# Attention between two mixture-of-experts layers: the layer-norm applies and the late finish move from VectorE to GpSimd

## Chip, cores and metric

One core of one Trainium2 chip. The metric is device microseconds of one execution, the median of several runs. The engines are TensorE (PE, with its weight loads as PEld), VectorE (DVE), ScalarE (ACT), GpSimd (POOL) and SyncE (SP).

## The reference

The input x has 4 x 1024 tokens of 128 features, all float32. Three layers follow each other:

```
x = x + 0.5 * ffn(layernorm(x))
x = x + cosformer(layernorm(x))
x = x + 0.5 * ffn(layernorm(x))

ffn(y):   w = softmax(y @ gate_w.T + expert_bias); the two largest of 8, divided by their sum
          out = sum over the two experts of w_e * (gelu(y @ w_up[e].T) @ w_down[e].T)
          return layernorm(out) + y
cosformer(y): q, k = relu(...), v for 16 heads of 64, each q and k times cos and sin of the position
          S += k v, z += k over the positions; num = q S, den = max(q z, 1e-6); (num / den) @ Wo + bo
```

layernorm subtracts the mean and divides by sqrt(variance + 1e-5); it has no weights.

## The kernel before

The tokens stand in 32 tiles of 128, four to a block, eight blocks. x_tok holds the residual stream in SBUF. The first FFN routes each token to two experts: it scatters rows by indirect DMAs into a table in HBM, loads pairs of tiles, and gathers the results back by indirect DMAs. Then comes the attention, then the second FFN.

The first FFN does not finish all of its blocks. Blocks 4 to 7 (late ones; EARLY is 4) are gathered, combined, normalized and added during attention blocks 0 to 4, and their first layer norm is made there, just before the attention needs it. In the same way the attention's output of block n - 1 is normalized during block n for the second FFN, and in blocks 6 and 7 the scatters of the second FFN's first half already go out.

The attention loops over 8 blocks n and 8 head pairs hp: 64 steps, s = 8 n + hp. Each engine has its own program, written out by hand in the order of its queue; semaphores join them. The causal sum is made by chunks of 128 positions: scores inside a chunk, a running state between chunks. Every product is made of three float16 products of a high and a low part, so each operand is split: ScalarE makes the high part, VectorE or GpSimd the low part. In one step:

- TensorE (step_body, L1034): scores (L1043), state products, the next step's q, k and v projections, then the output in two parts: probs times v, for which it waits for probs_lo, and q times state, for which it waits for q_lo and s_lo. It waits for k_lo before the state products.
- VectorE (step_body, L1252): scores times decay (L1257, two instructions), four running states (L1270), probs_lo (L1274), then what `beside` (L1295) puts into this step, then the key features (L1232, two), the low part of the output (L1241), the division (L1285, L1288, L1290), and k_lo (L1237).
- ScalarE: the high parts (L1153, L1164, L1173, and L1201, L1202 for the state's s_hi), ReLU of q and k (L1147).
- GpSimd (attention_pool, L1352): q_lo (L1376), s_lo (L1379, L1380, which wait for s_hi), trig_q for the next step (L1358, two), and then what stands behind it in this step: add_bias at hp 0 (L1364), ln_power at hp 1 and 4 (L419), one gather issue in each step of blocks 0 to 3 (L665), finish_power at hp 1 (L672), two scatter issues in the steps of the last blocks (L636).

`beside(n, hp)` holds the work that the change touches. At hp 0 combine(late), at hp 1 ln_stats(1, n - 1), at hp 2 ln_apply(1, n - 1) (L426, four tensor_scalar of 128x128, x minus mean, times the inverse deviation), at hp 3 finish_apply(late) (L705, four such on zt, and L710, x_tok += zt over 128x512), at hp 4 ln_stats(0, late), which waits for the sum of hp 3 (fin_x), at hp 6 ln_apply(0, late). hp 2 has its work in blocks 1 to 7, the late ones (hp 0, 3, 4 and 6) in blocks 1 to 4; blocks 5 and 6 hold pieces of the second FFN's gating and routing too. LN_ORDER is the one order in which all these layer norms share their small buffers (st6, mv, rstdh, xn_new); turn(r, n) is a place in it.

What reads xn_new: TensorE transposes it at the end of step 4 (1, n - 1) or 7 (0, late), ScalarE copies it, and ln_split (L460) takes its low part on VectorE at the end of step 5.

Of the kernel before, what the change touches and what calls it, by code (L numbers as in the profile page):

```python
# [26 lines left out]
NBLK = NTOK // BLK  # L27
# [72 lines left out]
def build(nc, d):  # L100

    with ExitStack() as ctx:
# [300 lines left out]

        def ln_stats(v, r, n):

            for t in range(TPB):
                i = nc.vector.bn_stats(st6[:, t, :], tile_of(x_tok, n, t))
            i.then_inc(ln_read, 1)
            v.wait_ge(ln_read, turn(r, n) + 1)
            for t in range(TPB):  # L410
                i = nc.vector.bn_aggr(mv[:, t, :], st6[:, t, :])
            i.then_inc(ln_mean, 1)
            v.wait_ge(ln_mean, turn(r, n) + 1)
            nc.vector.tensor_scalar(var4[:], mv[:, :, 1], LN_EPS, 4.0, ALU.add, ALU.mult).then_inc(ln_var, 1)
# [3 lines left out]
            g.wait_ge(ln_var, turn(r, n) + 1)  # L418
            nc.gpsimd.tensor_tensor(rstdh[:], var4[:], minus_half[:, 0:TPB], ALU.pow).then_inc(ln_rstd, 1)  # L419

        def ln_apply(v, r, n):

            v.wait_ge(ln_rstd, turn(r, n) + 1)
            v.wait_ge(ln_hi, turn(r, n) + 1)
            for t in range(TPB):
                i = nc.vector.tensor_scalar(xn_new[:, t, :], tile_of(x_tok, n, t), mv[:, t, 0:1], rstdh[:, t:t + 1],  # L426
                                            ALU.subtract, ALU.mult)
            i.then_inc(ln_norm, 1)

# [267 lines left out]
            v.wait_ge(f["fin_ag"], q + 1)  # L697
            nc.vector.tensor_scalar(fvar4[:], fmv[:, :, 1], LN_EPS, 4.0, ALU.add, ALU.mult).then_inc(f["fin_var"], 1)

        def finish_apply(v, q):  # L700

            tiles = slice((q % 8) * TPB, (q % 8 + 1) * TPB)
            v.wait_ge(f["fin_rstd"], q + 1)
            for t in range(TPB):
                i = nc.vector.tensor_scalar(zt[:, t, :], zt[:, t, :], fmv[:, t, 0:1], frstdh[:, t:t + 1],  # L705
                                            ALU.subtract, ALU.mult)
            i.then_inc(f["fin_z"], 1)
            v.wait_ge(f["fin_z"], q + 1)
            v.wait_ge(f["x_sum"], q // 4 + 1)
            nc.vector.tensor_tensor(x_tok[:, tiles, :], x_tok[:, tiles, :], zt[:], ALU.add).then_inc(f["fin_x"], 1)  # L710

        def spread(p, lag):

# [104 lines left out]
        def ffn_dve(v, k):  # L818

            def copy_in(G):  # L820
                v.wait_ge(f["x_tr"], G + 1)
                if G > 1:
                    v.wait_ge(f["up_done"], G - 1)
                nc.vector.tensor_copy(xs_T[G % 2], ps_x).then_inc(f["x_copied"], 1)

            def low(G):
                v.wait_ge(f["hi_act"], G + 1)
                nc.vector.scalar_tensor_tensor(h_lo[G % 4], h32[G % 2], s_h[:, 0:1], h_hi[G % 4], ALU.mult, ALU.subtract  # L828
                                               ).then_inc(f["lo_done"], 1)

            def take_y(G):
                v.wait_ge(f["down_done"], G + 1)
                if G > 2:
                    v.wait_ge(out_ys[G % 3], 16 * (G // 3))
                nc.vector.tensor_copy(y_sb[G % 3].rearrange("p s f -> p (s f)"), ps_y[G % 2]).then_inc(f["y_used"], 1)

            for i in (2 * k, 2 * k + 1):
                copy_in(NPAIR * i)
                copy_in(NPAIR * i + 1)
                for p in range(PAIRS_AND_MORE if i % 2 else NPAIR + 2):  # L840
                    G, q = NPAIR * i + p, 4 * (i - 1)
                    if 2 <= p < NPAIR + 2:
                        take_y(G - 2)
                    if p < NPAIR - 2:
                        copy_in(G + 2)
                    if p < NPAIR:
                        low(G)
                    if k and i % 2 == 0:
                        if p == 0:
                            v.wait_ge(a["att_x"], NBLK)  # L850
                            ln_stats(v, 1, NBLK - 1)
                        if p == 1:
                            ln_apply(v, 1, NBLK - 1)
                        if p == 4:
                            ln_split(v, NBLK - 1)
                            gate_logits(v, 1, NBLK - 1)
                            gating(v, 3, 0)
                        if 6 <= p < 9:
                            for j in range(3 * (p - 6) + 1, 3 * (p - 6) + 4):
                                gating(v, 3, j)  # L860
                        if p == 10:
                            route(v, 3)
                    if i % 2 and spread(p, 9):
                        b = (p - 9) // 4
                        finish_apply(v, q + b)
                        if k == 0:
                            v.wait_ge(f["fin_x"], q + b + 1)
                            ln_stats(v, 0, b)
                    if i % 2 and spread(p, 6):
                        combine(v, q + (p - 6) // 4)  # L870
                    if i % 2 and k == 0 and spread(p, 12):
                        ln_apply(v, 0, (p - 12) // 4)
                    if i % 2 and k == 0 and spread(p, 15):
                        ln_low(v, (p - 15) // 4)
            if k:
                for q in range(NBLK + EARLY, 2 * NBLK):
                    combine(v, q)
                    finish_apply(v, q)

        def ffn_pool(g, k):  # L880

# [342 lines left out]
        def attention_dve(v):  # L1224
# [127 lines left out]
        def attention_pool(g):  # L1352
# [16 lines left out]
            for b in range(B):  # L1369
                for u in range(UPB):  # L1370
                    n = b * UPB + u
                    for hp in range(NHP):
                        s = NHP * n + hp

                        g.wait_ge(a["q_hi_done"], s + 1)
                        nc.gpsimd.tensor_tensor(q_lo, arena_a[:, 0:2 * BLK], q_hi, ALU.subtract  # L1376
                                                ).then_inc(a["q_lo_done"], 1)
                        g.wait_ge(a["s_hi_done"], s + 1)
                        nc.gpsimd.tensor_tensor(s_lo[:, 0:2 * VZ], run_of(u, hp), s_hi[:, 0:2 * VZ], ALU.subtract)  # L1379
                        nc.gpsimd.tensor_tensor(s_lo[:, 2 * VZ:], s_pref, s_hi[:, 2 * VZ:], ALU.subtract  # L1380
                                                ).then_inc(a["s_lo_done"], 1)
# [296 lines left out]
```

## Time and profile before

| what | value |
|---|---|
| time, median of three runs | 1271.87 us (1268.58 to 1273.34) |
| the profiled execution, its own time | 1269.24 us |
| its span, first to last instruction | 1267.4 us |
| TensorE matmul busy | 923.7 us, 73% |
| VectorE busy | 1011.6 us, 80%, 2109 instructions |
| ScalarE busy | 709.3 us, 56% |
| GpSimd busy | 768.1 us, 61%, 635 instructions |
| granted TensorE clock, mean | 0.939 |

The attention runs from about 287 to 1010 us of the span. A share of busy time is an average over stages with different limits; an instruction's time includes what it waits for once it has been started, for instance for a port.

### The profile page before, as it was taken

The numbers are of one execution on the slowest core, as the hardware profiler recorded it, in microseconds if no ns is written. First come the engines' busy times: TensorE is split into PE (matmuls) and PEld (weight loads), VectorE is DVE, ScalarE is ACT, GpSimd is POOL, SyncE is SP. The second block draws the span as 40 slices with busy tenths as digits, with TensorE's granted clock in tenths as the row PEclk, the third lists the DMA queues.
The fourth block names the chain that finished last, engine by engine and source line by source line (L and its number), as shares of the span: only waits on it lengthen the run. The fifth ranks groups of instructions, "written<-read, shape, count | busy, mean of one in ns | idle before, by whom it ended". The sixth has DMA issues, their size and how long they took to land.

```text
span 1267.4 us, 32918 instructions
## 1 busy us (share of the span) xinstructions
PE 923.7 (73%) x12872; PEld 746.4 (59%) x12872; DVE 1011.6 (80%) x2109; ACT 709.3 (56%) x1014; POOL 768.1 (61%) x635
## 2 busy tenths in 40 slices
PE   3303988879987877878878987877988878849800
PEld 2303978766765655656656666655766657748700
DVE  7887777987889899889899888898888758538933
ACT  2112767657765755755655775755767546636600
POOL 2187737717768658658656565547887821767264
PEclk9999999999999999999999899999999879979955
DMA  9322424310000000000000000000000012334231
GB/s 335 125 110 77 141 75 116 99 39 6 11 6 8 8 6 8 8 6 8 8 6 2 2 2 1 3 1 14 17 12 14 20 54 70 95 98 121 75 91 51
DMA packets 69508, 61.77 MB, mean 49 GB/s; under 512 B 8304, under 2 KB 60016, under 8 KB 69104
## 3 DMA queue, kind: packets, MB, share of 16 engines
q1 hardware_dynamic: 60448, 42.64, 11.0%
q0 software_dynamic: 8192, 16.79, 4.1%
q8 instruction: 109, 1.79, 0.6%
q14 instruction: 39, 0.32, 0.1%
q10 hardware_dynamic: 720, 0.23, 0.1%
HBM read 30.80 MB, written 28.84 MB: 47 GB/s over the span
## 4 chain that ended last, share of the span: by engine, by line
DVE 25%; PE 24%; POOL 22%; issue 16%; ACT 10%; DMA 2%; DVEq 0%; POOLq 0%; SPq 0%; ACTq 0%
POOL xs L636 8%; POOL arena_a L1376 5%; DVE arena_a L1232 4%; PE bank L1043 3%; ACT arena_c L1153 3%; DVE arena_c L828 3%; PE bank L967 3%; POOL arena_a L1358 3%; DVE arena_b L1274 3%; POOL arena_b L665 2%; DVE xn_new L426 2%; PE bank L969 2%; PE bank L968 2%; POOL arena_c L1380 2%; ACT arena_b L1153 2%
## 5 line engine op out<-in xcount | busy, mean ns | idle before, releaser
L636 POOL DMA_INDIRECT xs<-xhl,slot_idx x128 | 155.1, 1211 | 97.4 <-issue 57.2
L803 ACT ACTIVATE arena_c<-bank,s_pre 128x1024 f32<-128x1024 f32 x92 | 102.4, 1113 | 163.2 <-PE bank L744 157.9
L1376 POOL TENSOR_TENSOR arena_a<-arena_a 128x1024 f16<-128x1024 f32 x64 | 139.6, 2181 | 54.2 <-ACT arena_a L1153 53.7
L1358 POOL TENSOR_TENSOR arena_a<-arena_b,trig_rows 128x512 f32<-128x512 f32 x128 | 160.2, 1272 | 6.8 <-issue 6.8
L1153 ACT ACTIVATE arena_c<-arena_a 128x1024 f16<-128x1024 f32 x64 | 67.6, 1057 | 162.7 <-DVE arena_a L1232 162.7
L757 PE MATMUL bank<-wdn_hi,arena_c 128*128 x736 | 131.1, 222 | 32.1 <-DVE arena_c L828 32.1
L665 POOL DMA_INDIRECT arena_b<-ys,slot_idx x96 | 108.7, 1132 | 66.3 <-DMA ys<-arena_b 38.7
L828 DVE SCALAR_TENSOR_TENSOR arena_c<-arena_c,s_h 128x1024 f16<-128x1024 f32 x92 | 125.0, 1359 | 22.1 <-ACT arena_c L808 20.3
L758 PE MATMUL bank<-wdn_hi,arena_c 128*128 x736 | 131.1, 222 | 0.0
L759 PE MATMUL bank<-wdn_lo,arena_c 128*128 x736 | 130.9, 222 | 0.0
L1153 ACT ACTIVATE arena_b<-arena_b 128x512 f16<-128x512 f32 x128 | 80.0, 625 | 62.1 <-DVE arena_b L1257 62.1
L1257 DVE TENSOR_TENSOR arena_b<-bank,decay 128x512 f32<-128x512 f32 x128 | 82.4, 686 | 38.2 <-PE bank L1043 37.6
L1274 DVE TENSOR_TENSOR arena_b<-arena_b 128x1024 f16<-128x1024 f32 x64 | 94.6, 1478 | 18.4 <-ACT arena_b L1153 18.3
L1379 POOL TENSOR_TENSOR arena_c<-arena_c 128x130 f16<-128x130 f32 x64 | 35.5, 554 | 120.9 <-ACT arena_c L1202 120.8
L808 ACT ACTIVATE arena_c<-arena_c,s_h 128x1024 f16<-128x1024 f32 x92 | 105.7, 1148 | 3.0
L742 PE MATMUL bank<-arena_b,wup_hi 128*128 128x256 f16 x368 | 103.2, 280 | 0.9 <-issue 0.2
L744 PE MATMUL bank<-arena_b,wup_lo 128*128 128x256 f16 x368 | 103.1, 280 | 0.0
L743 PE MATMUL bank<-arena_b,wup_hi 128*128 128x256 f16 x368 | 103.1, 280 | 0.0
L967 PE MATMUL bank<-wo_hi,arena_c 128*128 128x128 f16 x256 | 49.7, 229 | 65.6 <-DVE arena_c L1241 65.6
L1147 ACT ACTIVATE arena_b<-bank,bq_kept 128x512 f32<-128x512 f32 x128 | 87.3, 683 | 14.3 <-PE bank L969 13.8
L1232 DVE SCALAR_TENSOR_TENSOR arena_a<-bank,trig_cols 128x512 f32<-128x512 f32 x128 | 82.2, 682 | 15.2 <-PE bank L969 14.4
L757 PEld LDWEIGHTS bank<-wdn_hi,arena_c 128*128 128x128 f16 x736 | 73.2, 100 | 35.3 <-issue 34.2
(227 smaller groups left out, 3707.5 us busy)
## 6 DMA issues: line engine op xcount, KB each, us to landing
arena_b<-xs SPq DMA_DIRECT2D x92, 128.0 KB
ys<-arena_b SPq DMA_DIRECT2D x92, 128.0 KB
xs<-arena_c SPq DMA_DIRECT2D x2, 3072.0 KB, 18.1
arena_a<-in_w_up SPq DMA_DIRECT2D x1, 2048.0 KB, 13.8
arena_b<-in_w_down SPq DMA_DIRECT2D x1, 2048.0 KB, 14.4
xs<-xhl,slot_idx POOLq DMA_INDIRECT x128, 2.3
out_x<-x_tok SPq DMA_DIRECT2D x8, 256.0 KB, 2.7
arena_b<-ys,slot_idx POOLq DMA_INDIRECT x96
```

Of the source, the lines that this page charges most:

```text
L636: nc.gpsimd.indirect_dma_start(d["xs"][half], bass.IndirectOffsetOnAxis(slot_idx[:, half, choice, t:t + 1], axis=0), xhl[:, half, t, :], N ...
L665: nc.gpsimd.indirect_dma_start(rows_of(q)[:, t, choice, :], None, d["ys"][half], bass.IndirectOffsetOnAxis(slot_idx[:, half, choice, at:at ...
L757: nc.tensor.matmul(dst, hi, w_hi, start=(c + s == 0), stop=False, skip_group_check=True)
L758: nc.tensor.matmul(dst, lo, w_hi, start=False, stop=False, skip_group_check=True)
L759: i = nc.tensor.matmul(dst, hi, w_lo, start=False, stop=(c + s == CH), skip_group_check=True)
L808: nc.scalar.activation(h_hi[G % 4], h32[G % 2], ACT.Copy, scale=s_h[:, 0:1]).then_inc(f["hi_act"], 1)
L828: nc.vector.scalar_tensor_tensor(h_lo[G % 4], h32[G % 2], s_h[:, 0:1], h_hi[G % 4], ALU.mult, ALU.subtract).then_inc(f["lo_done"], 1)
L1153: nc.scalar.activation(dst, src, ACT.Copy, scale=scale).then_inc(done, 1)
L1232: i = nc.vector.scalar_tensor_tensor(to[:, :, g, :], keys, 0.0, trig, ALU.max, ALU.mult)
L1274: nc.vector.tensor_tensor(probs_lo, probs, probs_hi, ALU.subtract).then_inc(a["probs_lo_done"], 1)
L1358: i = nc.gpsimd.tensor_tensor(q_trig[h], q_relu[h], trig_rows[:, bass.ds(u * BLK, BLK)], ALU.mult)
L1376: nc.gpsimd.tensor_tensor(q_lo, arena_a[:, 0:2 * BLK], q_hi, ALU.subtract).then_inc(a["q_lo_done"], 1)
```

## The change

ln_apply and finish_apply take the engine as an argument. In the attention VectorE's `beside` no longer calls them; GpSimd does, behind its gather issue and ahead of its scatters. The calls in the FFN and in its tails stay on VectorE. Two waits are added: ln_stats waits until the apply before it has read mv, and ln_apply waits until ln_split has read xn_new, which VectorE's own order had ensured.

```
 def ln_stats(v, r, n):
+    if turn(r, n):
+        v.wait_ge(ln_norm, turn(r, n))
     for t in range(TPB):
...
-def ln_apply(v, r, n):
-    v.wait_ge(ln_rstd, turn(r, n) + 1)
-    v.wait_ge(ln_hi, turn(r, n) + 1)
+def ln_apply(eng, ops, r, n):
+    eng.wait_ge(ln_rstd, turn(r, n) + 1)
+    eng.wait_ge(ln_hi, turn(r, n) + 1)
+    eng.wait_ge(xhl_lo, 2 + len([at for at, _ in LN_ORDER[:turn(r, n)] if at]))
     for t in range(TPB):
-        i = nc.vector.tensor_scalar(xn_new[:, t, :], tile_of(x_tok, n, t), mv[:, t, 0:1], rstdh[:, t:t + 1],
+        i = ops.tensor_scalar(xn_new[:, t, :], tile_of(x_tok, n, t), mv[:, t, 0:1], rstdh[:, t:t + 1],
                                     ALU.subtract, ALU.mult)
...
-def finish_apply(v, q):
+def finish_apply(v, ops, q):
...
-        i = nc.vector.tensor_scalar(zt[:, t, :], zt[:, t, :], fmv[:, t, 0:1], frstdh[:, t:t + 1],
+        i = ops.tensor_scalar(zt[:, t, :], zt[:, t, :], fmv[:, t, 0:1], frstdh[:, t:t + 1],
                                     ALU.subtract, ALU.mult)
     i.then_inc(f["fin_z"], 1)
     v.wait_ge(f["fin_z"], q + 1)
     v.wait_ge(f["x_sum"], q // 4 + 1)
-    nc.vector.tensor_tensor(x_tok[:, tiles, :], x_tok[:, tiles, :], zt[:], ALU.add).then_inc(f["fin_x"], 1)
+    ops.tensor_tensor(x_tok[:, tiles, :], x_tok[:, tiles, :], zt[:], ALU.add).then_inc(f["fin_x"], 1)
...
 def beside(n, hp):
...
-    if hp == 2:
-        if n > 0:
-            ln_apply(v, 1, n - 1)
     if 0 < n <= EARLY:
         late = EARLY + n - 1
         if hp == 0:
             combine(v, late)
-        if hp == 3:
-            finish_apply(v, late)
         if hp == 4:
             v.wait_ge(f["fin_x"], late + 1)
             ln_stats(v, 0, late)
-        if hp == 6:
-            ln_apply(v, 0, late)
...
 (attention_pool, in each step)
     if n < EARLY:
         gather(g, EARLY + n, (hp,))
     if 0 < n <= EARLY and hp == 1:
         finish_power(g, EARLY + n - 1)
+    if n > 0 and hp == 2:
+        ln_apply(g, nc.gpsimd, 1, n - 1)
+    if 0 < n <= EARLY and hp == 3:
+        finish_apply(g, nc.gpsimd, EARLY + n - 1)
+    if 0 < n <= EARLY and hp == 6:
+        ln_apply(g, nc.gpsimd, 0, EARLY + n - 1)
     if 0 < n <= EARLY and hp == 4:
         ln_power(g, 0, EARLY + n - 1)
     at = 8 * (n - 6) + hp - 1
     if at >= 0:
         scatter(g, 2, (at + 1,) if at else (0, 1))
```

## Rows read from the trace of the kernel before

**Rows 1.** The page, part 4: the chain that ended last, shares by engine.
```profile
DVE 25%; PE 24%; POOL 22%; issue 16%; ACT 10%; DMA 2%; DVEq 0%; POOLq 0%; SPq 0%; ACTq 0%
```

**Rows 2.** Busy time by stretches: steps (0,3), (2,2), (2,3), (2,4), (2,6), (2,7).
```profile
core 0: us, PE busy (x) PEld busy (x) DVE busy (x) ACT busy (x) POOL busy (x), PEclk, DMA share, GB/s
316.64:326.13 9.49, 9.01 (x142) 6.81 (x143) 7.76 (x14) 7.24 (x12) 7.67 (x7) 1.00 0.03 9
487.25:498.30 11.05, 9.12 (x143) 6.81 (x143) 10.22 (x18) 7.08 (x12) 8.10 (x8) 1.00 0.03 8
498.30:512.20 13.90, 10.40 (x143) 7.77 (x143) 11.90 (x19) 7.08 (x12) 8.44 (x7) 0.89 0.03 7
512.20:523.66 11.46, 9.69 (x148) 7.38 (x148) 10.00 (x23) 7.67 (x14) 7.25 (x8) 0.99 0.02 6
533.88:544.91 11.03, 9.10 (x143) 6.79 (x142) 10.22 (x18) 7.07 (x12) 7.05 (x7) 1.00 0.05 14
544.91:554.78 9.87, 9.39 (x148) 7.24 (x148) 7.77 (x14) 7.78 (x14) 7.33 (x7) 1.00 0.01 2
```

**Rows 3.** Timeline of VectorE, step (2,2): start us, us, what.
```profile
490.04 1.22 DVE L1274 TENSOR_TENSOR arena_b<-arena_b 128x1024 f16<-128x1024 f32 x1 [0.25 <-ACT arena_b L1153]
491.18 2.76 DVE L426 TENSOR_SCALAR xn_new<-x_tok,mv,rstdh 128x128 f32<-128x128 f32 x4
```

**Rows 4.** Timeline of GpSimd, step (2,5), which starts at 523.66.
```profile
527.67 0.43 POOL L1379 TENSOR_TENSOR arena_c<-arena_c 128x130 f16<-128x130 f32 x1 [2.78 <-ACT arena_c L1202]
528.06 0.88 POOL L1380 TENSOR_TENSOR arena_c<-arena_c 128x390 f16<-128x390 f32 x1
528.89 2.51 POOL L1358 TENSOR_TENSOR arena_a<-arena_b,trig_rows 128x512 f32<-128x512 f32 x2
531.56 1.85 POOL L665 DMA_INDIRECT xhl<-ys,slot_idx  x1 [0.16 <-issue]
533.43 2.15 POOL L1376 TENSOR_TENSOR arena_a<-arena_a 128x1024 f16<-128x1024 f32 x1
```

**Rows 5.** Timeline of VectorE, step (2,5).
```profile
531.14 1.34 DVE L1237 TENSOR_TENSOR arena_c<-arena_a,arena_c 128x1024 f16<-128x1024 f32 x1
```

**Rows 6.** Timeline of GpSimd, step (6,2), which starts at 861.40.
```profile
864.45 2.14 POOL L1376 TENSOR_TENSOR arena_a<-arena_a 128x1024 f16<-128x1024 f32 x1
866.54 0.41 POOL L1379 TENSOR_TENSOR arena_c<-arena_c 128x130 f16<-128x130 f32 x1
...
867.74 2.47 POOL L1358 TENSOR_TENSOR arena_a<-arena_b,trig_rows 128x512 f32<-128x512 f32 x2
870.37 1.82 POOL L636 DMA_INDIRECT xs<-xhl,slot_idx  x1 [0.16 <-issue]
```

**Rows 7.** Timeline of VectorE, step (6,2).
```profile
864.19 7.10 DVE L1274 TENSOR_TENSOR arena_b<-arena_b 128x1024 f16<-128x1024 f32 x1 [0.25 <-ACT arena_b L1153]
871.22 1.11 DVE L426 TENSOR_SCALAR xn_new<-x_tok,mv,rstdh 128x128 f32<-128x128 f32 x4
```

**Rows 8.** Timeline of VectorE, step (6,4).
```profile
889.67 1.97 DVE L1274 TENSOR_TENSOR arena_b<-arena_b 128x1024 f16<-128x1024 f32 x1 [0.30 <-ACT arena_b L1153]
```

**Rows 9.** Timeline of GpSimd, step (6,4), which starts at 886.82.
```profile
888.40 2.14 POOL L1376 TENSOR_TENSOR arena_a<-arena_a 128x1024 f16<-128x1024 f32 x1
890.91 1.01 POOL L1379 TENSOR_TENSOR arena_c<-arena_c 128x130 f16<-128x130 f32 x1 [0.36 <-ACT arena_c L1202]
```

**Rows 10.** Groups of GpSimd's instructions by form: count, busy us, mean ns.
```profile
L419 POOL TENSOR_TENSOR rstdh<-var,minus_half 128x4 f32<-128x4 f32 x16 | 17.7, 1107 | 26.2 <-DVE var L414 26.0
L1581 POOL MEMSET bias_one<- 128x128 f16 x1 | 0.2, 205 | 0.0
```

**Rows 11.** Busy time by stretches: steps (4,3), (4,4), (5,2), (6,2), (6,4).
```profile
687.47:701.67 14.20, 10.70 (x143) 8.19 (x143) 11.90 (x20) 7.18 (x12) 7.48 (x6) 0.83 0.01 2
701.67:713.90 12.23, 10.47 (x148) 7.89 (x148) 10.08 (x23) 7.66 (x14) 5.88 (x7) 0.92 0.00 0
766.46:779.85 13.39, 9.59 (x143) 7.19 (x143) 11.81 (x23) 7.07 (x12) 6.48 (x6) 0.96 0.01 2
861.40:877.39 15.99, 10.26 (x143) 7.94 (x143) 14.54 (x18) 7.19 (x12) 11.51 (x11) 0.89 0.06 22
886.82:897.33 10.51, 9.62 (x148) 7.31 (x149) 8.54 (x15) 7.78 (x14) 9.52 (x8) 1.00 0.04 14
```

**Rows 12.** The page, part 5: the scatter issues as one group.
```profile
L636 POOL DMA_INDIRECT xs<-xhl,slot_idx x128 | 155.1, 1211 | 97.4 <-issue 57.2
```

More of the change, by code:

```diff
@@ L404, in ln_stats @@
         def ln_stats(v, r, n):
+            if turn(r, n):
+                v.wait_ge(ln_norm, turn(r, n))
             for t in range(TPB):
@@ L419, in ln_power, with ln_apply @@
             nc.gpsimd.tensor_tensor(rstdh[:], var4[:], minus_half[:, 0:TPB], ALU.pow).then_inc(ln_rstd, 1)
-        def ln_apply(v, r, n):
-            v.wait_ge(ln_rstd, turn(r, n) + 1)
-            v.wait_ge(ln_hi, turn(r, n) + 1)
+        def ln_apply(eng, ops, r, n):
+            eng.wait_ge(ln_rstd, turn(r, n) + 1)
+            eng.wait_ge(ln_hi, turn(r, n) + 1)
+            eng.wait_ge(xhl_lo, 2 + len([at for at, _ in LN_ORDER[:turn(r, n)] if at]))
             for t in range(TPB):
-                i = nc.vector.tensor_scalar(xn_new[:, t, :], tile_of(x_tok, n, t), mv[:, t, 0:1], rstdh[:, t:t + 1],
+                i = ops.tensor_scalar(xn_new[:, t, :], tile_of(x_tok, n, t), mv[:, t, 0:1], rstdh[:, t:t + 1],
                                             ALU.subtract, ALU.mult)
@@ L698, in combine, with finish_apply @@
             nc.vector.tensor_scalar(fvar4[:], fmv[:, :, 1], LN_EPS, 4.0, ALU.add, ALU.mult).then_inc(f["fin_var"], 1)
-        def finish_apply(v, q):
+        def finish_apply(v, ops, q):
             tiles = slice((q % 8) * TPB, (q % 8 + 1) * TPB)
@@ L704, in finish_apply @@
             for t in range(TPB):
-                i = nc.vector.tensor_scalar(zt[:, t, :], zt[:, t, :], fmv[:, t, 0:1], frstdh[:, t:t + 1],
+                i = ops.tensor_scalar(zt[:, t, :], zt[:, t, :], fmv[:, t, 0:1], frstdh[:, t:t + 1],
                                             ALU.subtract, ALU.mult)
@@ L709, in finish_apply @@
             v.wait_ge(f["x_sum"], q // 4 + 1)
-            nc.vector.tensor_tensor(x_tok[:, tiles, :], x_tok[:, tiles, :], zt[:], ALU.add).then_inc(f["fin_x"], 1)
+            ops.tensor_tensor(x_tok[:, tiles, :], x_tok[:, tiles, :], zt[:], ALU.add).then_inc(f["fin_x"], 1)
         def spread(p, lag):
@@ L852, in ffn_dve @@
                         if p == 1:
-                            ln_apply(v, 1, NBLK - 1)
+                            ln_apply(v, nc.vector, 1, NBLK - 1)
                         if p == 4:
@@ L864, in ffn_dve @@
                         b = (p - 9) // 4
-                        finish_apply(v, q + b)
+                        finish_apply(v, nc.vector, q + b)
                         if k == 0:
@@ L871, in ffn_dve @@
                     if i % 2 and k == 0 and spread(p, 12):
-                        ln_apply(v, 0, (p - 12) // 4)
+                        ln_apply(v, nc.vector, 0, (p - 12) // 4)
                     if i % 2 and k == 0 and spread(p, 15):
@@ L877, in ffn_dve @@
                     combine(v, q)
-                    finish_apply(v, q)
+                    finish_apply(v, nc.vector, q)
         def ffn_pool(g, k):
@@ L1301, in beside @@
                         ln_stats(v, 1, n - 1)
-                if hp == 2:
-                    if n > 0:
-                        ln_apply(v, 1, n - 1)
                 if 0 < n <= EARLY:
@@ L1308, in beside @@
                         combine(v, late)
-                    if hp == 3:
-                        finish_apply(v, late)
                     if hp == 4:
@@ L1313, in beside @@
                         ln_stats(v, 0, late)
-                    if hp == 6:
-                        ln_apply(v, 0, late)
                 if 1 < n <= EARLY + 1 and hp == 0:
@@ L1396, in attention_pool @@
                             finish_power(g, EARLY + n - 1)
+                        if n > 0 and hp == 2:
+                            ln_apply(g, nc.gpsimd, 1, n - 1)
+                        if 0 < n <= EARLY and hp == 3:
+                            finish_apply(g, nc.gpsimd, EARLY + n - 1)
+                        if 0 < n <= EARLY and hp == 6:
+                            ln_apply(g, nc.gpsimd, 0, EARLY + n - 1)
                         if 0 < n <= EARLY and hp == 4:
```

## The prediction

> **What bounds the kernel now.** The page's chain of waits [rows 1] is shared by VectorE (DVE), TensorE (PE) and GpSimd (POOL) with 22 to 25% each: no engine is the bound by itself, so I read the change step by step. Time stands 1269.24 us in the profiled execution (span 1267.4), 2.6 under the median 1271.87. What a measurement of this kernel can tell from no change is about 0.5%, 6.4 us.
>
> The attention has 64 steps; I write (block, step). A step is counted here from one L1257 to the next. In the table by stretches [rows 2] a step with nothing extra takes 9.49 us. Steps that hold the moved work are longer: (2,2) with L426 11.05, excess 1.56; (2,3) with L705 and L710 13.90, excess 4.41; (2,6) with L426 11.03, excess 1.54. The four L426 stand behind L1274 (probs_lo) and ahead of the key features on VectorE, and their 2.76 us [rows 3] go into the step nearly whole, less some slack.
>
> Why 2.76 for four small instructions? In (6,2) four took 1.11 [rows 7]. In (2,2) GpSimd runs its own chain at that moment, as it does in each step [rows 4]: L1379, L1380 (s_lo) from 4.01 us into the step, as soon as ScalarE has made s_hi, then two L1358 (trig) to 7.74, a gather issue, and L1376 (q_lo) for the next step. The two engines take turns, one tensor_scalar between two of GpSimd's instructions. That the reverse is possible too is what decides this change: L1274 and L1237 (k_lo), VectorE instructions with two operands in SBUF, also wait for GpSimd. In (6,4) L1274 asked during q_lo and ended 1.10 after q_lo's end [rows 8, 9], because s_lo was not ready yet. In (6,2) s_lo was ready; q_lo, s_lo and trig ran without a pause behind scatter issues, and L1274 got nothing until trig had ended at 870.21: 7.10 us instead of 1.22 [rows 3, 6, 7], and the step took 15.99 [rows 11]. I call this the trap.
>
> **The change part by part.** Eleven ln_apply (step 2 of blocks 1 to 7, step 6 of blocks 1 to 4) and four finish_apply (step 3 of blocks 1 to 4) move: 60 tensor_scalar and four tensor_tensor. Those that run in the two FFNs stay. No DMA moves and SP's queue isn't touched, but on GpSimd's queue gathers (blocks 0 to 3) stand ahead of the moved work, and q_lo and the scatters (blocks 6 and 7) behind it.
>
> *New waits.* ln_stats waits for the apply before it: at step 1 that was issued in step 6 of the block before, at step 4 in step 2; nothing. ln_apply's wait for xhl_lo is satisfied by ln_split at the end of step 5, some 9 us before GpSimd comes to it in step 6. ln_stats in step 4 waits for fin_x some 4 us into the step; GpSimd gives it by 3 at the latest (below). TensorE transposes at the ends of steps 4 and 7. All nothing; were GpSimd 2 us later, the fin_x wait would show first.
>
> *Price of a tensor_scalar on GpSimd.* No row shows one. Below stands a memset of 128x128, 0.205 [rows 10], which reads nothing; above L419, 1.11 for 128x4, a dear function. The nearest row is L1379, 0.43 for two streams of 130 [rows 4]: here one stream less, two per-partition operands more. I take 0.45, and 0.41 from one to the next, as L1380 starts 0.04 before L1379 ends: 1.68 for four. L710 becomes half an L1358 pair, 1.25. The Trainium skill (GPSIMD Engine Reference, section 4.1 Engine selection) would keep elementwise work on VectorE, but puts one-input work on GpSimd at roughly line rate. By that, as an estimate, 128 elements at its 1.2 GHz are 0.11, with the 0.2 fixed that L1379 and L1380 leave 0.31, and the sum would be that of the first rival.
>
> *Blocks 1 to 3.* Step 2 becomes a plain one: -1.56. GpSimd: trig ends at 7.74, k_lo, which asked at 7.48, gets in [rows 5], the gather that follows is held until k_lo is through and ends at 9.75, and today q_lo comes at once [rows 4]. Now 1.68 come between: q_lo starts at 9.77+1.68-0.03 = 11.42, which is 1.93 into step 3, and ends at 4.07. L1274 asks at 2.79 [490.04 less the start 487.25, rows 2, 3], s_lo is ready at 4.01. So q_lo ends just after s_lo is ready, behind a gather without a pause: the trap. From q_lo's end to trig's end it is 3.62 and to L1274's 4.70 [rows 6, 7]; in (6,2) 5.0 remained from there to the next step, once the four L426 are left out (15.99-9.89-1.11). Step 3: 4.07+4.70+5.0 = 13.8, against 13.90 now: -0.1. In such a step GpSimd catches up; trig ends at 7.7, the gather at 9.6, the four at 11.3, the add at 12.7, still inside the step, so step 4 stays. Step 6: -1.54. Step 7 falls into the trap as step 3 does: +13.8-9.49 = +4.3, on 9.87 [rows 2]. Per block +1.1, three times +3.3.
>
> *Block 4* has no gathers: k_lo waits from 7.5, gets the port when trig ends (8.82), GpSimd's four follow to 10.5, q_lo ends 3.15 into step 3: L1274 0.2 late, the step 9.8 against 14.20 [rows 11], -4.4. In step 3 the apply and the add end 2.3 into step 4, q_lo at 4.45; this chain had a pause (the wait for fin_z), so L1274 ends at 5.5, 1.5 late. In (6,4) 0.75 late cost 1.0 [rows 8, 11]; so step 4 is 11.46+2.0 = 13.5 against 12.23, +1.2. Steps 2, 6, 7: -1.56, -1.54, +0.3. Together -6.0.
>
> *Block 5*, step 2: 13.39 less the four L426's 2.76, plus some 0.5 for a gating product that then meets trig: -2.2. *Block 6*, step 2 is in the trap already; four instructions more behind trig hold L1274 1.68 longer, and VectorE's own 1.11 go: +0.6. *Block 7*, step 2 (taken as (2,2)): -1.56, but two scatters (1.21 each [rows 12]) follow the apply: q_lo starts at 8.82+1.68+2.4 = 12.9, 3.4 into step 3, the trap again: 3.4+2.1+4.70+5.0 = 15.2, +5.7; step 4, today 10.51 in such a place [rows 11], becomes plain, -1.0. Together +3.1.
>
> Sum: +3.3-6.0-2.2+0.6+3.1 = -1.2 on 1269.24: **1268 in the profiled execution, 1271 as a median.** VectorE's gain, 34 us if nothing came back (5x1.56+2.2+4x1.54+4x4.41), is given back at L1274 one step later.
>
> TensorE's granted clock is 0.83 to 0.96 in steps of over 13 us and 1.00 in the plain one [rows 2, 11]; that is in these prices already, as they come from whole steps.
>
> **The rivals.**
> *First, faster: L1274 gets in at q_lo's end.* Either a tensor_scalar takes under 0.43, so that q_lo ends before 4.01, or VectorE finds a gap in that chain. For: the turns in [rows 3], and 0.43 is within the price's range. Against: [rows 6, 7]. Step 3 becomes 9.49+1.4 = 10.9 (-3.0), step 7 +1.4, step 4 +2.0 (finish_apply then ends 2.9 into it, q_lo after L1274); per block -1.56-3.0+2.0-1.54+1.4 = -2.7, three times -8; block 6 0, block 7 +0.7: -15.5, **1256**. The Trainium skill (SBUF — State Buffer, section Who interferes with whom) says that whoever issues first holds the shared port for its whole instruction and the other blocks; taken so, a waiting VectorE would come in after every single instruction of GpSimd, and this would be the outcome. Rows 6 and 7 don't agree: it was passed over four times.
>
> *Second, slower: the price is 0.6 to 1.05.* At 0.75 four take 2.9, q_lo ends 5.3 into step 3: 15.0 (+1.1), step 7 +5.5, per block +3.5, three times +10.5; block 4 -2, block 5 -1.2, block 6 +1.8, block 7 +3.4: +12.5, **1285**. For: 1.11 for 4 elements of L419. Against: memset and L1379. It decides from about 0.6 (+6).
>
> *Third, slower: k_lo falls into the trap as well.* Where no gather stands between trig and the apply (blocks 4, 5, 7), L1237 waits from 7.5 and is passed over by the four and by q_lo: 7.74+1.68+2.1+1.08 = 12.6 instead of 8.82, so the step takes 12.7, not 9.49. Against the forecast that is +3.2 each in (4,2) and (4,6), some +4 in (5,2), +1.1 in (7,2): +11.5, **1282**. It decides as soon as VectorE is passed over in a chain that no DMA issue opened; for: (6,2); against: the turns of [rows 3], in such a chain.
>
> **How the numbers follow.** Forecast 0.36 (same 0.31, slower 0.04, faster 0.01: a price of 0.45 to 0.6 takes it from -1 to +6). First rival 0.33 (faster 0.31, same 0.02). Second 0.17, slower. Third 0.14 (slower 0.13, same 0.01). Faster 0.32, same 0.34, slower 0.34. Range 1254 to 1288: the first rival's 1256 with little beyond, the second's 1285 with little beyond; the 34 us of no return and a price of 1.05 (near 1297) stay outside. The forecast's own range is 1268 to 1278.
>
> **What would show it.** Right: steps 2 and 6 at 9.5, steps 3 and 7 of blocks 1 to 3 near 14, with L1274 there over 5 us; GpSimd's tensor_scalar at 0.45. Wrong: L1274 at 2.4 there (first rival); tensor_scalar at 0.6 or more (second); L1237 over 4 us in (4,2) (third); an idle VectorE ahead of L407 in step 4 (fin_x).

## The result and the profile after

The changed kernel takes 1289.16 us (median of six runs, 1287.23 to 1291.35), the kernel before 1272.16 in the six runs beside them: ratio 1.0135, 95% interval 1.0116 to 1.0154. It is slower by 1.4%, clear of the noise, and 1.2 us above the predicted range. The profiled execution took 1291.62 us, its span 1289.8. Lines of the code stand two to four lower or higher now: L1277 is probs_lo (L1274 before), L1372 q_lo, L1375 and L1376 s_lo, L1354 trig, L668 the gather, L639 the scatter, L429 the layer-norm apply, L708 and L713 the late finish, L1240 k_lo, L1260 the start of a step, L970 to L972 the output products.

Busy time and the chain of waits, from the page after (the totals, then the chain's shares by engine):

```profile
PE 933.6 (72%) x12872; PEld 755.8 (59%) x12872; DVE 1010.0 (78%) x2045; ACT 710.9 (55%) x1014; POOL 831.5 (64%) x699
...
POOL 32%; PE 23%; DVE 21%; issue 15%; ACT 7%; DMA 1%; DVEq 0%; POOLq 0%; SPq 0%; ACTq 0%
```

VectorE has 64 instructions fewer, yet its busy time fell by only 1.6 us, because an instruction that waits for its port counts as busy (L1277 with 7.5 us for 1.22, below). GpSimd gained 63 us and its share of the chain rose from 22 to 32% [rows 1].

The stretches of the kernel after, by step (columns as in [rows 2]): (2,2); (2,3), whole and in four pieces; (2,4), (2,6), (2,7), (4,3), (6,2), (7,3).

```profile
498.45:507.86 9.41, 8.95 (x142) 6.75 (x142) 7.74 (x14) 7.24 (x12) 7.92 (x7) 1.00 0.01 2
507.86:524.69 16.83, 10.70 (x143) 8.32 (x144) 13.92 (x15) 7.18 (x12) 16.48 (x17) 0.80 0.03 9
507.86:512.86 5.00, 4.30 (x50) 2.73 (x50) 4.52 (x7) 4.02 (x8) 4.95 (x6) 1.00 0.07 16
512.86:518.27 5.41, 0.00 (x0) 0.00 (x1) 5.41 (x2) 0.07 (x1) 5.25 (x6) 0.71 0.00 2
518.27:521.50 3.23, 3.23 (x51) 2.96 (x52) 2.07 (x5) 1.06 (x1) 3.18 (x4) 0.50 0.07 20
521.50:524.69 3.19, 3.17 (x45) 2.63 (x43) 1.92 (x4) 2.03 (x3) 3.11 (x4) 0.93 0.00 0
524.69:536.01 11.32, 9.56 (x148) 7.25 (x148) 9.99 (x23) 7.66 (x14) 8.77 (x8) 1.00 0.04 9
546.23:555.63 9.40, 8.94 (x142) 6.74 (x141) 7.75 (x15) 7.24 (x12) 6.94 (x6) 1.00 0.04 10
555.63:572.87 17.24, 11.17 (x148) 8.79 (x149) 13.87 (x15) 7.78 (x14) 12.01 (x12) 0.80 0.03 9
712.56:723.42 10.86, 9.18 (x142) 6.81 (x143) 9.32 (x14) 7.24 (x12) 10.86 (x10) 1.00 0.01 2
881.06:897.10 16.04, 10.31 (x143) 7.95 (x143) 13.52 (x15) 7.19 (x12) 14.90 (x15) 0.79 0.05 18
981.56:995.39 13.83, 10.39 (x143) 8.08 (x144) 7.73 (x15) 7.18 (x12) 12.77 (x14) 0.88 0.05 18
```

Set beside [rows 2, 11]: steps (2,2) and (2,6) gave up 1.6 us each, as wanted. Steps (2,3) and (2,7) took 2.9 and 7.4 more: with what step 2 and step 6 gave, that is some 7 us lost per block. The four pieces of (2,3) show TensorE with no matmul for 5.41 us; the granted clock is 1.00 before that (2.4 GHz), falls in it, and is 0.50 (1.2 GHz) for the first 3.23 us of the products behind it and 0.93 in the rest.

What held TensorE, from the timeline of the kernel after: GpSimd in (2,3), (4,3) and (7,3), then VectorE in the same three steps.

```profile
506.34 1.85 POOL L668 DMA_INDIRECT xhl<-ys,slot_idx  x1 [0.16 <-issue]
508.24 3.14 POOL L429 TENSOR_SCALAR xn_new<-x_tok,mv,rstdh 128x128 f32<-128x128 f32 x4
511.35 2.11 POOL L1372 TENSOR_TENSOR arena_a<-arena_a 128x1024 f16<-128x1024 f32 x1
513.43 0.42 POOL L1375 TENSOR_TENSOR arena_c<-arena_c 128x130 f16<-128x130 f32 x1
513.82 0.87 POOL L1376 TENSOR_TENSOR arena_c<-arena_c 128x390 f16<-128x390 f32 x1
514.66 2.47 POOL L1354 TENSOR_TENSOR arena_a<-arena_b,trig_rows 128x512 f32<-128x512 f32 x2
...
710.87 4.10 POOL L429 TENSOR_SCALAR xn_new<-x_tok,mv,rstdh 128x128 f32<-128x128 f32 x4
714.95 2.12 POOL L1372 TENSOR_TENSOR arena_a<-arena_a 128x1024 f16<-128x1024 f32 x1
717.04 1.41 POOL L1375 TENSOR_TENSOR arena_c<-arena_c 128x130 f16<-128x130 f32 x1
...
986.52 2.13 POOL L1372 TENSOR_TENSOR arena_a<-arena_a 128x1024 f16<-128x1024 f32 x1
...
510.71 7.51 DVE L1277 TENSOR_TENSOR arena_b<-arena_b 128x1024 f16<-128x1024 f32 x1 [0.30 <-ACT arena_b L1156]
...
521.13 0.23 DVE L1288 TENSOR_SCALAR arena_c<-bank,s_eps 128x8 f32<-128x8 f32 x1 [1.12 <-PE bank L972]
...
715.40 2.75 DVE L1277 TENSOR_TENSOR arena_b<-arena_b 128x1024 f16<-128x1024 f32 x1 [0.30 <-ACT arena_b L1156]
...
984.40 1.22 DVE L1277 TENSOR_TENSOR arena_b<-arena_b 128x1024 f16<-128x1024 f32 x1 [0.30 <-ACT arena_b L1156]
```

Read first the price: four tensor_scalar in 3.14 us, 0.78 each. Then the order of (2,3): gather, four, q_lo, s_lo, trig, each within 0.05 us of the one before, until 517.13. L1277 asked at 510.71, during the fourth tensor_scalar, and ended 1.09 after that, at 518.22: it was passed over at the five boundaries between the fourth tensor_scalar, q_lo, the two s_lo and the two trig. In (4,3) there is no gather, and L1277 ended at 718.15, 1.08 after q_lo (the s_lo behind it took 1.41, as it waited in turn). In (7,3) L1277 was done at once, while GpSimd issued two scatters; there q_lo came late, at 986.52.

TensorE's waits in (2,3) and (7,3) of the kernel after (engine line <- what it waited for: us, times, longest):

```profile
PE bank L970 <- DVE arena_b L1277: 5.9, 1, 5.9
...
PE bank L970 <- POOL arena_c L1376: 3.2, 1, 3.2
```

Summed over the steps of each block, the attention changed by -1.1 (block 0, in which nothing was moved), +6.9, +7.1, +6.6, -2.8, -2.2, +0.1 and +2.1, together +16.7 us. The medians differ by 17.0. The two profiled executions differ by 22.4, of which 5.2 is a later start of the attention (292.7 against 287.5); over the profiled executions of all the kernels here that start lies anywhere from 287.5 to 295.4, with no relation to what was changed.

### The profile page after: what moved, and what is told of

It is laid out like the page before. It is cut to its first block, busy times and chain, and to the rows that moved or that the text cites. A ratio compares the mean times of both kernels' runs of the same rounds, so it can differ in the third digit from the quotient of the medians.

```text
span 1289.8 us, 32933 instructions
## 1 busy us (share of the span) xinstructions
PE 933.6 (72%) x12872; PEld 755.8 (59%) x12872; DVE 1010.0 (78%) x2045; ACT 710.9 (55%) x1014; POOL 831.5 (64%) x699
## 4 chain that ended last, share of the span: by engine, by line
POOL 32%; PE 23%; DVE 21%; issue 15%; ACT 7%; DMA 1%; DVEq 0%; POOLq 0%; SPq 0%; ACTq 0%
POOL xs L639 8%; POOL arena_a L1372 7%; POOL arena_a L1354 5%; DVE arena_b L1277 4%; PE bank L970 3%; POOL arena_c L1376 3%; DVE arena_c L831 3%; POOL arena_b L668 2%; PE bank L971 2%; PE bank L972 2%; POOL xhl L668 2%; PE bank L1046 2%; PE bank L745 2%; DVE arena_a L1235 2%; PE bank L747 2%
## 5 line engine op out<-in xcount | busy, mean ns | idle before, releaser
L639 POOL DMA_INDIRECT xs<-xhl,slot_idx x128 | 154.4, 1206 | 98.3 <-issue 57.1
L1354 POOL TENSOR_TENSOR arena_a<-arena_b,trig_rows 128x512 f32<-128x512 f32 x128 | 160.2, 1272 | 8.5 <-issue 8.5
L1372 POOL TENSOR_TENSOR arena_a<-arena_a 128x1024 f16<-128x1024 f32 x64 | 139.2, 2175 | 33.9 <-ACT arena_a L1156 33.3
L668 POOL DMA_INDIRECT arena_b<-ys,slot_idx x96 | 108.8, 1133 | 68.1 <-DMA ys<-arena_b 40.5
L1277 DVE TENSOR_TENSOR arena_b<-arena_b 128x1024 f16<-128x1024 f32 x64 | 133.4, 2085 | 17.1 <-ACT arena_b L1156 17.1
L1260 DVE TENSOR_TENSOR arena_b<-bank,decay 128x512 f32<-128x512 f32 x128 | 82.4, 686 | 42.8 <-PE bank L1046 42.5
L745 PE MATMUL bank<-arena_b,wup_hi 128*128 128x256 f16 x368 | 105.0, 285 | 0.9
L746 PE MATMUL bank<-arena_b,wup_hi 128*128 128x256 f16 x368 | 104.8, 285 | 0.0
L970 PE MATMUL bank<-arena_c,arena_b 128*128 128x65 f16 x512 | 58.5, 201 | 49.8 <-DVE arena_b L1277 49.7
L1375 POOL TENSOR_TENSOR arena_c<-arena_c 128x130 f16<-128x130 f32 x64 | 33.4, 522 | 93.3 <-ACT arena_c L1205 93.3
## 6 DMA issues: line engine op xcount, KB each, us to landing
arena_a<-in_w_up SPq DMA_DIRECT2D x1, 2048.0 KB, 13.2
arena_b<-in_w_down SPq DMA_DIRECT2D x1, 2048.0 KB, 13.5
```

Of the source, the lines that this page charges most:

```text
L639: nc.gpsimd.indirect_dma_start(d["xs"][half], bass.IndirectOffsetOnAxis(slot_idx[:, half, choice, t:t + 1], axis=0), xhl[:, half, t, :], N ...
L668: nc.gpsimd.indirect_dma_start(rows_of(q)[:, t, choice, :], None, d["ys"][half], bass.IndirectOffsetOnAxis(slot_idx[:, half, choice, at:at ...
L745: nc.tensor.matmul(dst, w_hi, x_hi, start=True, stop=False)
L1277: nc.vector.tensor_tensor(probs_lo, probs, probs_hi, ALU.subtract).then_inc(a["probs_lo_done"], 1)
L1354: i = nc.gpsimd.tensor_tensor(q_trig[h], q_relu[h], trig_rows[:, bass.ds(u * BLK, BLK)], ALU.mult)
```

## Experiments

All are edits of the changed kernel, and each ratio is against the kernel before, run beside it. (n,3), (n,4) and (n,7) mean blocks 1 to 3.

**1. The price.** GpSimd's tensor_scalar gets two constants in place of the per-partition mean and inverse deviation, so this kernel leaves the normalization out.

```diff
-  i = ops.tensor_scalar(xn_new[:, t, :], ..., mv[:, t, 0:1], rstdh[:, t:t + 1],
+  i = ops.tensor_scalar(xn_new[:, t, :], ..., *((0.0, 0.5) if ops is nc.gpsimd else (mv.., rstdh..)),
   (the same in finish_apply)
```

> GpSimd's 60 tensor_scalar take the constants 0 and 0.5 in place of the mean and the inverse deviation of each partition, so the normalization is left out; all else as in the change. Theory (the price of a tensor_scalar decides whether L1277, probs_lo, is passed over in steps 3 and 7 of blocks 1 to 3): if the price falls to 0.43 or less, probs_lo there takes about 2.3 us, the steps 10.5 to 11 and the kernel 1256 to 1265; at 0.45 to 0.5 the steps take near 14 and the kernel 1271 or so, as the prediction's sum had it; if it stays at 0.78, nothing changes (1289) and the per-partition operands are not what costs. Rival (GpSimd is simply the longer engine there, and each microsecond on it is one of the step): steps 3 and 7 shrink by four times the fall of the price and no more, 16.9 to 15.6 at 0.45.

1283.25 us, ratio 1.0059 [1.0037, 1.0081]. One instruction takes 0.63 to 0.72, mostly 0.65, where it waits for nothing, so the two per-partition operands cost only some 0.13 of the 0.78. Timeline of this kernel, GpSimd and then VectorE in (2,3), which starts at 504.63:

```profile
504.99 2.51 POOL L429 TENSOR_SCALAR xn_new<-x_tok 128x128 f32<-128x128 f32 x4
507.47 2.12 POOL L1372 TENSOR_TENSOR arena_a<-arena_a 128x1024 f16<-128x1024 f32 x1
509.55 0.42 POOL L1375 TENSOR_TENSOR arena_c<-arena_c 128x130 f16<-128x130 f32 x1
509.94 1.94 POOL L1376 TENSOR_TENSOR arena_c<-arena_c 128x390 f16<-128x390 f32 x1
...
507.47 3.68 DVE L1277 TENSOR_TENSOR arena_b<-arena_b 128x1024 f16<-128x1024 f32 x1 [0.30 <-ACT arena_b L1156]
```

Here L1277 got in ahead of s_lo's second half, which took 1.94 instead of 0.87; so also in (3,3), and these steps took 12.8. In (1,3) and in (n,7), with the same chain, L1277 took 6.8 to 6.9 and the step 16.7 to 17.4. With both outcomes in one execution, the run shows that the price matters (of the 17 us some 6 came back by the medians, nearer 10 by the ratios) but does not tell the accounts of the trap apart.

**2. The passing over.** GpSimd waits for its own last moved instruction before it goes on to q_lo; the work is the same.

```diff
   ln_apply(g, nc.gpsimd, 1, n - 1)                 (hp 2)
+  g.wait_ge(ln_norm, turn(1, n - 1) + 1)
   finish_apply(g, nc.gpsimd, EARLY + n - 1)        (hp 3)
+  g.wait_ge(f["fin_x"], EARLY + n)
   ln_apply(g, nc.gpsimd, 0, EARLY + n - 1)         (hp 6)
+  g.wait_ge(ln_norm, turn(0, EARLY + n - 1) + 1)
```

> The change with a pause: GpSimd waits for its own apply (ln_norm) or sum (fin_x) to be complete before it goes on to q_lo; the work is the same. Theory (a chain without a pause passes VectorE over): probs_lo (L1277 in the change) gets the port between the fourth tensor_scalar and q_lo, ends near 4.6 us into the step and takes under 2.5 us instead of 7.5; q_lo and s_lo come later (s_lo ends near 8), so steps 3 and 7 of blocks 1 to 3 take about 13.5 instead of 16.8 to 17.3, and the kernel about 1269. Rival (GpSimd's length): the steps stay at 16.8 or grow by the wait, 1289 or more.

1270.52 us (1265.86 to 1277.14), ratio 0.9979 [0.9956, 1.0001]. Timeline of this kernel, GpSimd and VectorE in (2,3), from 506.56, and in (2,7), from 552.95:

```profile
506.93 4.19 POOL L429 TENSOR_SCALAR xn_new<-x_tok,mv,rstdh 128x128 f32<-128x128 f32 x4
...
553.25 3.14 POOL L429 TENSOR_SCALAR xn_new<-x_tok,mv,rstdh 128x128 f32<-128x128 f32 x4
556.47 2.64 POOL L1372 TENSOR_TENSOR arena_a<-arena_a 128x1024 f16<-128x1024 f32 x1
...
509.40 1.23 DVE L1277 TENSOR_TENSOR arena_b<-arena_b 128x1024 f16<-128x1024 f32 x1 [0.29 <-ACT arena_b L1156]
...
555.78 1.34 DVE L1277 TENSOR_TENSOR arena_b<-arena_b 128x1024 f16<-128x1024 f32 x1 [0.29 <-ACT arena_b L1156]
```

L1277 fell from 7.5 to 1.2 and 1.3, though GpSimd did the same work at the same price. A 0.08 us pause gave back 18.6 us: L1277's wait is the mechanism of the loss. One thing is odd: in all three (n,3) VectorE came in ahead of the pause, during the fourth tensor_scalar, which took 1.83 in (2,3) for its 0.78 (hence 4.19 for the four). Steps (n,3) took 12.1 to 13.6 and (n,7) some 12.1, not 9.5, since q_lo is still late; (n,4), with the pause behind the sum, took 13.2 to 16.5 against some 11.5 before.

**3 and 4. Half of the change each.** Only the layer-norm applies move, or only the late finish; the other half goes back to VectorE.

```diff
-  finish_apply(g, nc.gpsimd, EARLY + n - 1)        (3: back in beside, hp 3)
```
```diff
-  ln_apply(g, nc.gpsimd, 1, n - 1)                 (4: both back in beside, hp 2 and 6)
-  ln_apply(g, nc.gpsimd, 0, EARLY + n - 1)
```

> Only the ln_apply move to GpSimd; finish_apply is back on VectorE. Theory: steps 2 and 6 take 9.4; in steps 3 of blocks 1 to 3 probs_lo is still passed over (7.5 us) and finish_apply's 2 us come behind it, about 18.7; steps 7 about 17.2; the kernel near 1298, slower than the whole change. Rival (finish_apply on GpSimd is what costs): steps 3 at 13.9 as before, the kernel below 1272.

> Only finish_apply moves; the ln_apply are back on VectorE. Theory: step 3 of blocks 1 to 4 becomes a plain one (9.4 instead of 13.9), and since GpSimd waits for fin_z between the fourth tensor_scalar and the sum, probs_lo of step 4 gets in there and is not passed over (under 2.5 us); q_lo and s_lo come some 4 us late, so step 4 takes 13 to 14.5 instead of 11.5; steps 2, 6 and 7 as before the change; about 1264, faster than both kernels. Rival (any chain of GpSimd work ahead of q_lo falls into the trap): probs_lo over 5 us in step 4, which takes 16 or more, and the kernel 1272 or above.

The applies alone: 1297.48 us in its one timed run, L1277 7.4 to 7.5 in all of (n,3) and (n,7), and in (6,3) too. The step (n,3) was 16.8 to 17.3, shorter than the 18.7 expected; that the finish, which it still holds on VectorE, was partly hidden is the likely reason and was not tested. The finish alone: 1268.21, 4 us above what was expected, ratio 0.9955 [0.9922, 0.9989], L1277 never over 1.36 in (n,4). The whole loss comes from the applies.

**5. Where no gather stands.** The work moves in blocks 4 and 5 alone.

```diff
-  if n > 0 and hp == 2:                            (hp 3 and 6: n == EARLY)
+  if n in (4, 5) and hp == 2:
```

> The work moves only where neither a gather nor a scatter stands on GpSimd's queue: in block 4 (two ln_apply and finish_apply) and block 5 (one ln_apply); in blocks 1 to 3, 6 and 7 it stays on VectorE. Theory: block 4 takes 91.6 instead of 94.5 us and steps 2 and 3 of block 5 take 10.4 and 11.6 instead of 13.4 and 11.3, as in the change, and all other steps stay; 5 us less than before, 1268. Rival (the move costs by itself, trap or not): 1274 or more.

1269.04 us, ratio 0.9966 [0.9949, 0.9984]; block 4 took 89.7 instead of 94.5, and (5,2) 10.37 instead of 13.39, of which (5,3), at 12.67, took 1.4 back. The change pays where its chain has no indirect DMA at its head.

**6. The waits alone.** All the work back on VectorE, with the added waits kept.

```diff
-  (the three calls in attention_pool)              (all three back in beside)
```

> All the moved work back on VectorE at its old places; only the new waits on ln_norm and xhl_lo stay. Theory: the waits cost nothing, 1272 to 1274. Rival (the new waits hold VectorE): above 1278, with idle time of VectorE ahead of the layer norm's statistics.

1272.47 us, ratio 0.9998 [0.9977, 1.0018]. The waits cost nothing that can be measured.

**7. The parts that pay.** The finish moves in blocks 1 to 4, the applies in blocks 4 and 5 only.

```diff
-  if n > 0 and hp == 2:                            (hp 6: n == EARLY; hp 3 unchanged)
+  if n in (4, 5) and hp == 2:
```

> A version meant to be faster than both: finish_apply on GpSimd in blocks 1 to 4 (its wait for fin_z is a pause of its own), ln_apply on GpSimd in blocks 4 and 5 only. Theory: steps 3 and 4 of blocks 1 to 3 take 9.4 and 14.6 instead of 13.9 and 11.5 (-1.3 a block), block 4 -2.9, block 5 -2.7; 9.5 us less than before, about 1263. Rival (the parts get in each other's way): no less than finish_apply alone, 1268.

1264.45 us, ratio 0.9934 [0.9912, 0.9956]: 0.7% faster than the kernel before, and so faster than both. Its stretches (2,3) and (2,4):

```profile
499.01:508.45 9.44, 8.96 (x142) 6.76 (x142) 7.76 (x14) 7.24 (x12) 6.93 (x6) 1.00 0.01 2
508.45:522.86 14.41, 10.66 (x148) 8.36 (x149) 9.76 (x24) 7.78 (x14) 14.10 (x14) 0.88 0.05 11
```

Against 13.90 and 11.46 [rows 2], step 3 gives 4.5 and step 4 takes 3.0 back: 1.5 us per block from a move of 4.4 us of excess.

**8. A pause ahead of the chain.** In blocks 1 to 3 GpSimd writes one element behind the gather and waits for it; then the chain runs as in the changed kernel, with no pause inside.

```diff
+  if 0 < n < EARLY and hp in (2, 3, 6):
+      nc.gpsimd.memset(joined_to, 0.0).then_inc(joined, 1)
+      g.wait_ge(joined, 3 * (n - 1) + {2: 1, 3: 2, 6: 3}[hp])
```

> The change with a pause at the other end: in steps 2, 3 and 6 of blocks 1 to 3 GpSimd makes a memset of one element behind the gather issue and waits until it is complete, and only then goes on to the apply; from there to q_lo, s_lo and trig nothing pauses, as in the change. Theory (it is the indirect DMA issue at the head of the chain that lets GpSimd pass VectorE over; the same chain without one, in step 3 of block 4, let probs_lo in): probs_lo in steps 3 and 7 of blocks 1 to 3 gets in at the next end of an instruction and takes under 2.9 us, the steps 12 to 13.5 and the kernel about 1270. Rival (any chain without a pause ahead of probs_lo passes it over, whatever stands at its head): probs_lo at 7.4 to 7.6 us, steps at 17, the kernel at 1289 to 1291.

1278.63 us (1274.92 to 1284.72), ratio 1.0042 [1.0023, 1.0062]. Timeline of this kernel, GpSimd and VectorE in (2,3), from 501.21 (its line numbers are two higher):

```profile
499.69 1.84 POOL L670 DMA_INDIRECT xhl<-ys,slot_idx  x1 [0.16 <-issue]
501.54 0.12 POOL L1396 MEMSET joined_to<- 128x1 f32 x1
501.76 4.19 POOL L431 TENSOR_SCALAR xn_new<-x_tok,mv,rstdh 128x128 f32<-128x128 f32 x4
505.93 2.12 POOL L1374 TENSOR_TENSOR arena_a<-arena_a 128x1024 f16<-128x1024 f32 x1
...
504.06 1.23 DVE L1279 TENSOR_TENSOR arena_b<-arena_b 128x1024 f16<-128x1024 f32 x1 [0.30 <-ACT arena_b L1158]
...
510.93 0.23 DVE L1290 TENSOR_SCALAR arena_c<-bank,s_eps 128x8 f32<-128x8 f32 x1 [3.19 <-PE bank L974]
```

probs_lo was over 2.1 nowhere in these steps: with the chain no longer joined to the gather, VectorE got in. The pause also moved the chain by some 0.17 us, so that L1279 asked at the boundary between the third and the fourth tensor_scalar and not 0.1 to 0.2 into the fourth, and this run doesn't separate the two. Against the moment of asking as the whole cause: in (1,3) of experiment 1 L1277 asked 0.06 us before the end of the fourth and was passed over. The time stayed 8 us above what was expected, and the last row says why: q_lo ended only 6.84 into the step and s_lo behind it, so VectorE waited 3.19 for TensorE's output products, which wait for s_lo. Steps (n,3), (n,4) and (n,7) took 12.8 to 14.1. So the four instructions at 0.78 ahead of q_lo, with the short pause, made (n,3) and (n,7) 3.3 to 4.5 longer than a plain step (9.49) even where nobody is passed over.

**9 and 10. The chain's length.** GpSimd does two, or one, of the four tiles; the others are left as they are, by VectorE too. These kernels leave work out and test only the length of the chain; their times are not gains of a usable version.

```diff
-  for t in range(TPB):
+  for t in range(2 if ops is nc.gpsimd else TPB):  (10: 1)
```

> GpSimd normalizes two of the four tiles of each apply and finish, the other two are left as they are; all else as in the change. Two take 2 x 0.78 = 1.6 us, nearly what the prediction had for four (1.68), so this is the change at the predicted price. Theory (the prediction's steps were right and the price alone was too small): in steps 3 and 7 of blocks 1 to 3 q_lo ends about 4.0 us into the step, on the edge of s_lo's readiness: probs_lo (L1277) either near 5.9 us and the steps near 14, as forecast, or near 2.3 us and the steps near 11, as in the first rival; the kernel between 1256 and 1273 in either case. Rival (something else made the kernel slower than forecast): 1280 or more, though the price is the predicted one.

> The same with one tile of four on GpSimd and three left as they are: a chain of 0.8 us. Theory: q_lo ends near 3.3 us into steps 3 and 7 of blocks 1 to 3, before s_lo is ready, so probs_lo takes 1.5 to 1.8 us and the steps 9.8 to 10.3; steps 2 and 6 at 9.4; the kernel 1240 to 1248, since nearly all of VectorE's gain stays. Rival (the gather ahead or the length of GpSimd's queue costs, whatever the chain behind it): steps 3 and 7 above 12, the kernel above 1260.

Two tiles: 1257.65 us, ratio 0.9885 [0.9856, 0.9915]. One: 1248.49, ratio 0.9823 [0.9788, 0.9858]. Timeline of the kernel with two, GpSimd and VectorE in (2,3), from 492.99:

```profile
493.36 1.59 POOL L429 TENSOR_SCALAR xn_new<-x_tok,mv,rstdh 128x128 f32<-128x128 f32 x2
494.92 2.12 POOL L1372 TENSOR_TENSOR arena_a<-arena_a 128x1024 f16<-128x1024 f32 x1
497.06 1.36 POOL L1375 TENSOR_TENSOR arena_c<-arena_c 128x130 f16<-128x130 f32 x1
...
495.83 2.31 DVE L1277 TENSOR_TENSOR arena_b<-arena_b 128x1024 f16<-128x1024 f32 x1 [0.30 <-ACT arena_b L1156]
...
500.33 0.23 DVE L1288 TENSOR_SCALAR arena_c<-bank,s_eps 128x8 f32<-128x8 f32 x1 [0.40 <-PE bank L972]
```

Two at 0.78 are as long, 1.59, as the prediction took four to be. q_lo ended at 497.04, 4.05 into the step, s_lo came 0.02 later, and in that gap L1277 got in and ended 1.10 after q_lo. The step took 10.41. By length of the chain, (2,3) took 9.64 (one), 10.41 (1.59 us), 12.83 (2.51, experiment 1, in which others took 17) and 16.83 (3.14): not a slope but a cliff, between 1.6 and 3.1 us, with both outcomes at 2.5. That it lies where s_lo is ready before q_lo ends fits the 0.02 us gap here, but no run moved s_lo alone. Scatters can stand in the gather's place: (7,3) took 16.7 and 16.6 in these two, with L1277 at 7.42 and 6.66.

## Why the prediction was wrong

The step that failed is the **price of a tensor_scalar on GpSimd**. It was taken as 0.45 from L1379 [rows 4]; it is 0.78. The bounds, 0.205 and 1.11 [rows 10], held it; the choice between them didn't. L1379 has two streams, and the two per-partition operands were taken to cost about what the second stream saves; experiment 1 shows that the instruction costs 0.65 with constants already, and 0.13 more with the two per-partition operands. What happened is the second rival, the price of 0.6 to 1.05, to which the prediction gave 0.17.

**Its size.** The second rival's own sum, 1285 at 0.75 (its terms add up to 1284), was too small as well, through a second term: what remains of a step behind L1277. The prediction took 5.0, by leaving out of (6,2) the 1.11 of the four L426. The kernel after shows (6,2) without these four on VectorE: 16.04 against 15.99, so they had not been on the path; VectorE waits for TensorE's products there, L1288 by 1.12 in (6,2) as in (2,3). The remainder is 6.1 in (6,2) and 6.5 in (2,3). The granted clock hardly accounts for it: it was 0.89 in (6,2) before and 0.79 after, in steps of the same length. With both terms the working closes: in (2,3) q_lo ended at 5.60 (predicted 4.07), L1277 4.76 later (4.70), the rest took 6.47 (5.0), sum 16.83. In each of (n,3) and (n,7) that is some 3.0 more than forecast, and per block +6.6 to +7.1 for +1.1.

**The trap itself** was foreseen in its place, (n,3) and (n,7), with L1277 over 5 us, and experiment 2 shows it as the cause. But the condition was drawn too wide. At the length that the prediction assumed it does not close: experiment 9 had q_lo end at 4.05, forecast 4.07, and VectorE got in. At that length, with half of the moved tiles left out, 1257.65 was measured, close to the first rival's 1256 and not the forecast's 1271; only in (7,3), behind scatters, did the trap close at it as forecast (7.42). In blocks 1 to 3 it took the longer chain to make the place foreseen the place of the loss: that the place came out right is in part luck, as two errors, a price too low and a condition too wide, cancelled there.

**Block 4**: -2.8 for -6.0. Step 3 took 10.86 instead of 9.8, step 7 11.29 instead of 10.2: the longer chain makes q_lo, and so L1277 and s_lo, later. Step 4 took 12.60, less than the 13.5 forecast. Steps 0 and 1 took 2.0 more together; step 1 lies anywhere from 9.8 to 12.0 in the other executions, 9.80 and 11.71 in experiments 5 and 7 with the same work moved in steps 2, 3 and 6, so that part need not be the change's; without it, in experiment 5, the block gave 4.7. **Block 5**: -2.2, as forecast, but by luck of two parts: step 2 gave 3.0 and not 2.2, and steps 0 and 3 took 0.8 more together. **Block 6**: +0.1 for +0.6. The forecast put the four instructions' 1.68 into the trap; they stand behind trig, where L1277 had come in already. **Block 7**: +2.1 for +3.1, by another way: at 0.78 q_lo came 4.96 into (7,3), so L1277 was through before it, and TensorE waited 3.2 for s_lo instead.

**The third rival** did not happen: k_lo never took over 1.4 in the kernel after. Its test, passing over in a chain that no DMA issue opened, is answered by (4,3) with 2.75, and by experiment 8.

**The waits** cost nothing, as said (experiment 6), and fin_x was in time: (2,4) took 11.32 against 11.46.

The Trainium skill (GPSIMD Engine Reference, section 4.1 Engine selection) keeps elementwise work on VectorE, and the runs agree, 0.28 from one instruction to the next there [rows 7] and 0.78 on GpSimd; its roughly line rate for one-input work, from which the prediction estimated 0.31, is not met, not even with constants (0.65). The Trainium skill (SBUF — State Buffer, section Who interferes with whom) has the shared port held for one whole instruction at a time: (4,3) and experiment 8 agree; in (2,3) VectorE waited for more than one instruction, passed over at five boundaries in a row.

## What to carry to other kernels

Moving work off a busy engine gives back what it delays on the new engine, where that is on the path: look first at what is queued behind the new place (here q_lo and s_lo), and price the moved instruction by a run of that very form, since the nearest row had 0.43 and the instruction takes 0.78. Where a cost has a cliff, work out at which length it decides and how far the estimate lies from it; here a chain of 3.1 us lost 17 us, and one of 1.6 us, with half of its work left out, gained 14. And split a change by place before judging it: the same move paid in blocks 4 and 5 and for the late finish (0.9934 together).

## What had not been expected of the hardware

- VectorE's instruction with two SBUF operands was passed over for 6.7 to 7.5 us only in GpSimd chains that ran without a gap from an indirect DMA issue on; a wait of 0.1 us ahead of the chain (experiment 8) or one behind its four instructions (experiment 2) ended it. In (n,3) of experiment 2 VectorE came in even during the fourth, ahead of that wait, with the same starts in (2,3) to within 0.02 us as in the kernel after. So the runs show what ended the passing over, and not by what rule GpSimd passes VectorE over: that is open.
- Within one execution of experiment 1, steps of the same chain, in which the start of q_lo and the moment that L1277 asked lay within 0.1 us of each other, took 12.8 in (2,3) and (3,3), and 16.7 to 17.4 in (1,3) and (n,7). That these tens of ns decide it is likely and was not tested.
- A GpSimd tensor_scalar of 128x128 float32 takes 0.78 us with two per-partition operands and 0.65 with constants; a tensor_tensor of 128x130 with float16 output takes 0.42 on the same engine.
